# A vision tower on one core: the first stage's order by table piece, empty rows in three transfers, and PE's other order in the image steps

## Chip, cores and metric

One core of a Trainium2 chip. The time is the device time of one execution in microseconds (us), median of three runs. All three runs of the kernel before lie between 3657.6 and 3659.5.

## What is computed

The reference, cut to what matters (H is 12 heads, E is 192, V is 50257):

```python
h = patches(x) @ W.T + b                        # 64 images, 196 tokens, hidden 192
xn = layernorm(layernorm(h)) * ln_w
avg_wte = mean(wte, axis=0)                     # over 50257 rows
Q = xn * W_qk                                   # one vector per head, 12 heads
attn = softmax(causal(Q @ Q.T / sqrt(192)))
out = attn @ (xn - avg_wte) * 1/(1..196)
h = h + concat_heads(out) @ W_o.T
# then a mixture of 8 experts, top 2, capacity 3920 rows each
xf = layernorm(h); w, top = top2(softmax(xf @ gate_w.T))
buf[expert, place] = xf                         # rows in order of tokens, empty rows where none
y = buf + w2 @ (silu(g) * u),  g, u = w13 @ (rmsnorm(2 * buf) * norm_w)
out = h + w * y[both choices]
```

## The kernel before

The program is written by hand for five engines with semaphores between them; each engine runs its instructions in the order of the text. It has three parts.

**First stage.** The mean of `wte` needs 38.6 MB. The table comes in 28 pieces (`WCHUNKS`) of 14 x 128 rows and a rest of 81 rows, through the three slots of `stream`; piece k goes to slot k mod 3. Every third piece (k mod 3 = 2) is summed by PE, with matmuls by ones (L503); the other two by DVE (`wte_rows`, L947), whose partial sums PE adds into the same PSUM bank (L509). SP issues piece k when piece k - 3 has been summed (`load_wte`, L380). Beside that the stage prepares weights. **W_o** is 18 parts: PE turns a part (L520), ACT copies the high half (L778), DVE makes the low half (L954). The first expert's FFN weights are eight **units**: three DMAs into `r13` and `r2` (L389, L391, L393, `load_unit`), PE turns `r13` (L551, L552), ACT and DVE make high and low parts (L783, L962), then the same for `r2` (L556, L788, L969). On PE all W_o parts come with pieces 0 to 5, three per piece, and a unit before every second piece from 6 on. On SP W_o's DMAs (L414) stand after pieces 0 to 2, and the unit loads stand between the pieces. SP also loads X, the pixels of an image, in six DMAs (L371), and ACT aligns them in nine copies (L803). After the last piece and the average, PE computes the first token groups of image 0 (`tok`, L578).

**Image steps.** `over_steps` runs step -1 to step 65. A step has 12 slots, one per head of the image `at`: the scores (L596), which DVE reduces to a maximum (L987), ACT exponentiates (L842), and POOL scales (L1286); PE turns them four slots later (`turn`, L604), ACT and DVE write `PT` (L830, L1009); every second slot PE multiplies by V (`sum_v`, L617 to L627), ACT and DVE write `OT` (L848, L850, L1168, L1171), and one slot later PE projects with W_o (`project`, L640). Numbers are kept as a high and a low f16 part, so DVE and ACT each have a pass for every product. In the same slots the next images' tokens are computed in 11 groups (`tok`; the last group of an image is in slot 3), the next image's `xn` is turned (L667, slot 9, copied by ACT at L863 and L864 and its low part by DVE at L1092), the previous image's `xf` is turned (L693, L696, slot 10, copied by ACT at L868 and L869 in slot 11), and two images back are routed and written. Both turns use the PSUM bank `pSTG`. ACT aligns image at + 3 in slots 3 to 11; its first copy waits for X and for the token group of slot 3:

```python
if n == 0:
    sc.wait_ge(x_in, 96 * (at.t + 1))
    wait(sc, tok_done, at.t - 1)
```

**Experts.** 64 chunks of 490 rows, gathered from `BUF` in DRAM. Rows of `BUF` that no token takes must hold the empty row, so SP first writes 64 chunks of it (L429): 22 DMAs at the start of step -1, 22 in step 0, 20 in step 1, each time behind the X loads of that step. POOL waits for all of them in slot 11 of step 1 before its first scatter.

Of the kernel before, what the change touches and what calls it, by code (L numbers as in the profile page):

```python
# [24 lines left out]
IMAGES, CH, SIDE, PATCH = 64, 3, 224, 16  # L25
GRID = SIDE // PATCH
TOK = GRID * GRID
R = TOK // 2
# [28 lines left out]
WROWS = 14  # L57
WCHUNKS = VOCAB // 128 // WROWS
# [32 lines left out]
def build(nc, x, tok_W, tok_b, ln_w, W_qk, W_o, wte, gate_w, w13, w2, norm_w, out):  # L91
    ctx = ExitStack()
    with ctx:
# [265 lines left out]

        @block.sync  # L360
        def _(sp):
# [21 lines left out]
            def load_unit(v, pc, i, e):  # L383

                if not (isinstance(v, int) and v < 2):
                    wait_first(sp, u13_done, v - 1)
                    wait_first(sp, u2_done, v - 1)
                rows13 = w13[bass.ds(e, 1), bass.ds((2 * i + pc) * 128, 128), :]
                sp.dma_start(r13[:, pc, 0:E], rows13.rearrange("o p e -> (o p) e")).then_inc(r13_in[pc], 16)  # L389
                rows13 = w13[bass.ds(e, 1), bass.ds((2 * i + pc) * 128, 128), 128:E]  # L390
                sp.dma_start(r13[:, pc, E:256], rows13.rearrange("o p e -> (o p) e")).then_inc(r13_in[pc], 16)  # L391
                block2 = w2[bass.ds(e, 1), pc * 96:pc * 96 + 96, bass.ds(i * 128, 128)]
                sp.dma_start(r2[:, pc, :], block2.rearrange("o p h -> (o p) h")).then_inc(r13_in[pc], 16)  # L393
# [12 lines left out]
            load_wte(0)  # L406
            load_wte(1)
            load_wte(2)
            sp.wait_ge(pt_done, 17)

            for r, lo, hi in ((raw, 0, 128), (raw2, 128, E)):
                src = W_o[lo:hi, :].rearrange("p (h e) -> p h e", h=HEADS)
                for col, a, b in ((0, 0, 128), (HEADS * 128, 128, E)):
                    sp.dma_start(r[:, col:col + HEADS * (b - a)].rearrange("p (h e) -> p h e", h=HEADS), src[:, :, a:b]  # L414
                                 ).then_inc(wo_in, 16)
            for k in range(3, WCHUNKS):
                v = (k - PAIRS - 3) // 2
                if (k - PAIRS) % 2 and 0 <= v < PER_EXPERT:
                    load_unit(v, v % 2, v // 2, 0)
                load_wte(k)  # L420
                if k == WCHUNKS // 2:
                    load_x(At(0, 1))
            sp.wait_ge(w_red, dve_sums(WCHUNKS - 3) + 1)
            sp.dma_start(stream[0:WREST, WCHUNKS % 3, 0:E], wte[WCHUNKS * WROWS * 128:VOCAB, :]).then_inc(w_in[WCHUNKS % 3], 16)
            sp.wait_ge(fill_ready, 1)

            def empty_slots(first, last):
                for k in range(first, last):
                    sp.dma_start(BUF[k * CHUNK:(k + 1) * CHUNK, :].rearrange("(p r) c -> p r c", p=R), empty[:]  # L429
                                 ).then_inc(empty_out, 16)  # L430

            def step(at, nxt, main, prev, prev2):
# [4 lines left out]
                if isinstance(at.t, int) and at.t < 2:  # L437

                    third = -(-CHUNKS // 3)
                    empty_slots((at.t + 1) * third, min((at.t + 2) * third, CHUNKS))  # L440
# [35 lines left out]
        def _(pe):  # L476
# [35 lines left out]
            pe.wait_ge(wo_in, 64)  # L512
            for q in range(PAIRS):
                for k in range(3):
                    n = 3 * q + k
                    pe.wait_ge(pt_dve, n) if n >= 2 else pe.wait_ge(pt_act, 10)
                    bank = banks[:, n % 2, 0:E]
                    for r, lo, hi in ((raw, 0, 128), (raw2, 128, E)):
                        part = 2 * q + k if k < 2 else HEADS + q
                        mm = pe.transpose(bank[:, lo:hi], r[:, part * 128:part * 128 + 128], id32[0:hi - lo, 0:hi - lo])  # L520
                    mm.then_inc(pt_done, 1)
                wte_sum(q)
# [34 lines left out]


            for k in range(PAIRS, WCHUNKS):
                v = (k - PAIRS) // 2  # L560
                if (k - PAIRS) % 2 == 0 and v < PER_EXPERT:
                    unit13(v, v % 2)
                    unit2(v, v % 2)
                wte_sum(k)
            pe.wait_ge(w_in[WCHUNKS % 3], 16 * (WCHUNKS // 3 + 1))
            pe.matmul(pSTG[0:R, 0:E], ones32[0:WREST, :], stream[0:WREST, WCHUNKS % 3, 0:E], start=False, stop=True, skip_group_check=True).then_inc(w_sum, 1)
# [79 lines left out]
            def step(at, nxt, main, prev, prev2):  # L646
                for s in range(HEADS):
# [21 lines left out]
                    q = (s - 7) // 2  # L669
                    if s % 2 and (main if q >= 0 else prev):  # L670
                        project(at.shift(q // PAIRS), q % PAIRS)
                    if nxt and s < 4:
                        tok(at.shift(1), s)
                    if nxt and s > 4 and not (isinstance(at.t, int) and at.t + 2 >= IMAGES):
                        tok(at.shift(2), s)
                    if prev2 and s == 5:

                        a = at.shift(-2)
# [19 lines left out]
                    if prev2 and s == 0:  # L698
# [705 lines left out]
```

## Time and profile before

| what | value |
|---|---|
| median of three runs | 3659.09 us |
| the profiled execution | 3655.57 us |
| its span | 3653.8 us |
| granted clock of TensorE, mean | 0.977 |
| busy share: PE, DVE, ACT, POOL | 93%, 79%, 73%, 61% |
| HBM traffic | 63 GB/s over the span |

The profiled execution is one run, 3.5 us under the median. The span is the time between its first and last instruction. A busy share is an average over the three parts, which differ: it does not tell what bounds any of them. The granted clock is in shares of full speed; of its two levels, 1.2 and 2.4 GHz, 0.5 and 1.00 are the readings.

### The profile page before, as it was taken

Reading aid. Unit: us, or ns where it says so; the run is one execution under the profiler, and the core shown is the slowest. Engines: PE = TensorE matmul, PEld = TensorE weight load, DVE = VectorE, ACT = ScalarE, POOL = GpSimd, SP = SyncE. Lnnn points to the kernel's source line nnn. Section 1 sums busy time; section 2 is a strip of 40 time slices with the busy share of each in tenths; the row PEclk is TensorE's granted clock in tenths of the full one; section 3 lists DMA queues with packets and bytes.
Section 4 is the critical chain, followed back from the end, with each engine's and each line's share of the span. In section 5 each row is a group of like instructions: output and inputs, shape, how many; then the busy total and the mean of one; then the engine's idle time right before and its main releaser. Section 6 shows DMA issues by size and latency. Waiting matters only on the chain.

```text
span 3653.8 us, 97707 instructions
## 1 busy us (share of the span) xinstructions
PE 3404.2 (93%) x34016; PEld 2918.9 (80%) x34016; DVE 2894.0 (79%) x10984; ACT 2671.1 (73%) x8160; POOL 2219.2 (61%) x4002
## 2 busy tenths in 40 slices
PE   4479999999999999999999999999996999999998
PEld 2259999999999999999999999999984666666665
DVE  4459999999999999999999999999994454544543
ACT  1048888888888888888888888888873555555554
POOL 1025666666666666666666666666664667666666
PEclk8689999999999999999999999999998999999999
DMA  6584112112112112112112112112102344434433
GB/s 210 206 290 127 37 44 49 38 42 50 37 40 53 38 39 53 38 39 54 38 38 54 38 38 55 37 37 55 25 16 57 64 68 71 68 65 66 67 55 39
DMA packets 275937, 231.50 MB, mean 63 GB/s; under 512 B 86281, under 2 KB 261818, under 8 KB 271866
## 3 DMA queue, kind: packets, MB, share of 16 engines
q1 hardware_dynamic: 180218, 185.84, 18.9%
q0 software_dynamic: 95232, 39.41, 7.4%
q8 instruction: 275, 4.51, 0.5%
q14 instruction: 212, 1.74, 0.2%
HBM read 151.57 MB, written 77.97 MB: 63 GB/s over the span
## 4 chain that ended last, share of the span: by engine, by line
PE 51%; DVE 33%; issue 7%; POOL 3%; ACT 3%; DMA 2%; SPq 1%; DVEq 0%; POOLq 0%; ACTq 0%
PE banks L532 13%; PE banks L640 8%; PE banks L735 6%; PE banks L596 6%; DVE PT L1009 5%; DVE L L1001 5%; DVE banks L987 4%; PE banks L578 4%; DVE L L998 3%; PE banks L604 3%; PE banks L624 2%; PE banks L617 2%; DVE OT L1168 2%; DVE OT L1171 2%; POOL out L1374 1%
## 5 line engine op out<-in xcount | busy, mean ns | idle before, releaser
L1286 POOL TENSOR_SCALAR P<-P,rinv,nreg 98x98 f32<-98x98 f32 (+1 forms) x1536 | 824.3, 545 | 680.6 <-DVE rinv L1026 674.4
L640 PE MATMUL banks<-wo,OT 128*98 128x192 f16 x6912 | 636.9, 247 | 20.6 <-DVE OT L1171 20.1
L842 ACT ACTIVATE P<-banks,nm 98x98 f32<-98x98 f32 (+1 forms) x1536 | 569.9, 378 | 115.1 <-DVE nm L987 114.3
L1374 POOL DMA_INDIRECT out<-stream,desti x256 | 484.8, 1894 | 260.3 <-ACT stream L923 184.4
L596 PE MATMUL banks<-XT,L 128*98 128x98 f16 (+1 forms) x7680 | 627.6, 229 | 1.6 <-DVE L L1001 1.1
L823 ACT ACTIVATE L<-xT,q 128x196 f16<-128x196 f32 x1536 | 617.7, 452 | 9.3
L640 PEld LDWEIGHTS banks<-wo,OT 128*98 128x98 f16 x6912 | 583.5, 124 | 35.0 <-DVE OT L1171 34.8
L532 PE MATMUL banks<-zT,w13t 128*128 128x490 f16 x2560 | 566.7, 370 | 12.6 <-DVE w2t L969 11.6
L578 PE MATMUL banks<-wtok,X 96*98 96x192 f32 x2048 | 544.6, 375 | 0.7 <-DVE hbuf L1070 0.7
L596 PEld LDWEIGHTS banks<-XT,L 128*98 128x98 f16 x7680 | 518.0, 126 | 2.7 <-DVE L L1001 2.6
L532 PEld LDWEIGHTS banks<-zT,w13t 128*128 128x128 f16 x2560 | 242.9, 97 | 249.9 <-issue 15.3
L1195 DVE TENSOR_TENSOR raw<-banks,raw 128x490 f32<-128x490 f32 x256 | 171.2, 669 | 335.8 <-ACT raw L883 327.9
L987 DVE CUSTOM_DVE_ANT_0 banks<-banks,mask 98x98 f32<-98x98 f32 (+1 forms) x1536 | 434.9, 324 | 0.2 <-issue 0.2
L578 PEld LDWEIGHTS banks<-wtok,X 96*98 96x98 f32 x2048 | 430.2, 274 | 1.5 <-issue 1.0
L803 ACT ACTIVATE X<-X 32x560 f32<-32x560 f32 (+1 forms) x576 | 367.1, 637 | 79.8 <-PE banks L578 62.1
L1001 DVE SCALAR_TENSOR_TENSOR L<-xT,q,L 64x196 f16<-64x196 f32 x768 | 407.5, 531 | 11.1
L830 ACT ACTIVATE PT<-banks 98x294 f16<-98x294 f32 x768 | 309.5, 403 | 117.3 <-PE banks L604 117.0
L1009 DVE TENSOR_TENSOR PT<-banks,PT 98x294 f16<-98x294 f32 x768 | 356.9, 465 | 27.0 <-ACT PT L830 3.3
L998 DVE SCALAR_TENSOR_TENSOR L<-xT,q,L 128x196 f16<-128x196 f32 x768 | 327.9, 427 | 46.7 <-ACT L L823 44.7
L604 PE MATMUL banks<-id,P 98*98 98x98 f32 x2304 | 327.0, 251 | 24.9 <-DVE PT L1009 22.5
L1345 POOL DMA_INDIRECT BUF<-zrow,sloti x256 | 265.8, 1038 | 95.8 <-issue 95.5
L624 PE MATMUL banks<-PT,V 98*128 98x196 f16 x2304 | 306.9, 247 | 0.0
(198 smaller groups left out, 6556.1 us busy)
## 6 DMA issues: line engine op xcount, KB each, us to landing
X<-x SPq DMA_DIRECT2D x384, 189.0 KB, 4.0
stream<-L_attn_wte SPq DMA_DIRECT2D x28, 1344.0 KB, 8.0
BUF<-empty SPq DMA_DIRECT2D x64, 375.2 KB
rows<-BUF SPq DMA_DIRECT2D x64, 294.0 KB
out<-hout SPq DMA_DIRECT2D x64, 147.0 KB
r<-L_ffn_w SPq DMA_DIRECT2D x64, 96.0 KB, 2.1
rows<-BUF SPq DMA_DIRECT2D x64, 81.2 KB
BUF<-zrow,sloti POOLq DMA_INDIRECT x256, 2.6
```

Source lines behind the costliest of these rows:

```text
L532: mm = pe.matmul(o, w13t[:, pe_, w, col:col + 128], zT[:, pc, z, :], start=(n == 0), stop=(n == 4))
L578: mm = pe.matmul(pACC[0:R, half * E:half * E + E], xtok[:, at.par, R * half:R * half + R, q], wtok[:, q, :], start=(q == 0), stop=(q == 7))
L596: mm = pe.matmul(o, Lh[:, lp, s], XT[:, at.par, part, ab, 0:cols], start=(n == 0), stop=(n == 4))
L640: mm = pe.matmul(o, OT[:, p, op, k, R * half:R * half + R], wo[:, wp, 3 * q + k, :], start=(q == 0 and half == 0 and k == 0 and (op, wp) = ...
L823: sc.activation(L[:, h % 3, k, :], xT[:, at.par, ab, :], ACT.Copy, scale=q2[:, ab, h:h + 1]).then_inc(lhi, 1)
L842: sc.activation(P[:, h % 4, cols], banks[0:R, h % 2, cols], ACT.Exp, bias=nm[:, h % 2, half:half + 1], scale=-1.0, accum_out=sums[:, h % 4 ...
L987: top_of = ve.tensor_tensor_reduce(out=o, in0=o, in1=mask[:, R - R * half:TOK], scale=-SC, scalar=3e38, op0=ALU.add, op1=ALU.min, accum_ou ...
L998: ve.scalar_tensor_tensor(out=Lh[:, 1, :], in0=xT[:, at.par, 0, :], scalar=q2[:, 0, h:h + 1], in1=Lh[:, 0, :], op0=ALU.mult, op1=ALU.subtract)
L1001: ve.scalar_tensor_tensor(out=Lh[64:128, 2, :], in0=xT[64:128, at.par, 1, :], scalar=q2[64:128, 1, h:h + 1], in1=Lh[64:128, 2, :], op0=ALU ...
L1009: ve.tensor_tensor(PT[:, (h // 2) % 2, 1, h % 2, :], pT[0:R, 0:3 * R], PT[:, (h // 2) % 2, 0, h % 2, :], ALU.subtract).then_inc(pt_lo, 1)
L1286: po.tensor_scalar(P[:, h % 4, cols], P[:, h % 4, cols], rinv[:, h % 4, half:half + 1], nreg[:, half:half + 1], ALU.mult, ALU.mult).then_i ...
L1374: po.indirect_dma_start(res, bass.IndirectOffsetOnAxis(ap=desti[0:size, pc, m, :], axis=0), yout[0:size, pc, m, :], None, bounds_check=N - ...
```

## The change

In the first stage each table piece is loaded on its own, without a block of three ahead. The units 0 and 1 are loaded by SP ahead of the pieces, units 2 to 7 by ACT's queue, each after ACT has finished the unit two before. W_o's DMAs stand after piece 4. With each piece goes one preparation step: a unit for pieces 0 to 7, a W_o part for 8 to 25. The first seven token groups of image 0 go with pieces 21 to 27. The empty rows are three DMAs, of 22, 22 and 20 chunks, issued by ACT as the first thing of steps -1, 0 and 1. In the image steps PE computes the token group ahead of the projection, and turns `xf` in slot 11, behind the scores, instead of at the end of slot 10.

```diff
+        def unit_loads(eng, pc, i, e):
+            rows13 = w13[bass.ds(e, 1), bass.ds((2 * i + pc) * 128, 128), :]
+            eng.dma_start(r13[:, pc, 0:E], rows13.rearrange("o p e -> (o p) e")).then_inc(r13_in[pc], 16)
...
@@ sync @@
             load_x(At(0, 0))
-            load_wte(0)
-            load_wte(1)
-            load_wte(2)
-            sp.wait_ge(pt_done, 17)
...
-            for k in range(3, WCHUNKS):
-                v = (k - PAIRS - 3) // 2
-                if (k - PAIRS) % 2 and 0 <= v < PER_EXPERT:
-                    load_unit(v, v % 2, v // 2, 0)
+            unit_loads(sp, 0, 0, 0)
+            unit_loads(sp, 1, 0, 0)
+            for k in range(WCHUNKS):
                 load_wte(k)
+                if k == 4:
+                    sp.wait_ge(pt_done, 17)
...
-            sp.wait_ge(fill_ready, 1)
-
-            def empty_slots(first, last):
-                for k in range(first, last):
-                    sp.dma_start(BUF[k * CHUNK:(k + 1) * CHUNK, :].rearrange("(p r) c -> p r c", p=R), empty[:]
-                                 ).then_inc(empty_out, 16)
@@ tensor @@
+                    if prev and s == 11:
...
                         mm.then_inc(ftp_done, 1)
+                    if nxt and s < 4:
+                        tok(at.shift(1), s)
+                    if nxt and s > 4 and not (isinstance(at.t, int) and at.t + 2 >= IMAGES):
+                        tok(at.shift(2), s)
+                    q = (s - 7) // 2
+                    if s % 2 and (main if q >= 0 else prev):
+                        project(at.shift(q // PAIRS), q % PAIRS)
...
-            pe.wait_ge(u2_lo, PER_EXPERT)
-            for s in TOK_SLOTS[:-4]:
-                tok(At(0, 0), s)
+            for k in range(WCHUNKS):
+                if k < PER_EXPERT:
+                    unit13(k, k % 2)
+                    unit2(k, k % 2)
+                elif k < PER_EXPERT + 3 * PAIRS:
+                    wo_part(k - PER_EXPERT)
+                wte_sum(k)
+                n = k - (WCHUNKS - len(TOK_SLOTS[:-4]))
+                if n >= 0:
+                    tok(At(0, 0), TOK_SLOTS[n])
@@ scalar @@
-            for n in range(9):
-                align(At(0, 0), n)
             for v in range(PER_EXPERT):
                 unit13(v, 0, v, 0)
                 unit2(v, v % 2, 0, v // 2)
+                if v + 2 < PER_EXPERT:
+                    unit_loads(sc, v % 2, v // 2 + 1, 0)
+            for n in range(9):
+                align(At(0, 0), n)
+            for n in range(3 * PAIRS):
+                sc.wait_ge(pt_done, 18 + n)
+                sc.activation(wo[:, 0, n, :], banks[:, n % 2, 0:E], ACT.Copy, scale=WOS).then_inc(pt_act, 1)
...
+            sc.wait_ge(fill_ready, 1)
+            def fill(first, last):
+                dst = BUF[first * CHUNK:last * CHUNK, :].rearrange("(k p r) c -> p k (r c)", p=R, r=5)
+                src = empty[:].rearrange("p (o r) c -> p o (r c)", o=1).to_broadcast([R, last - first, 5 * ROW])
+                sc.dma_start(dst, src).then_inc(empty_out, 16)
...
             def step(at, nxt, main, prev, prev2):
+                if at.t < 2:
+                    third = -(-CHUNKS // FILLS)
+                    fill((at.t + 1) * third, min((at.t + 2) * third, CHUNKS))
@@ vector @@
-            for v in range(PER_EXPERT):
-                unit13(v, 0, v, 0)
-                unit2(v, v % 2, 0, v // 2)
-                for _ in range(2):
-                    wte_rows()
-            while wte_next[0] < WCHUNKS:
+            for k in range(WCHUNKS):
                 wte_rows()
+                n = k - PER_EXPERT
+                if k < PER_EXPERT:
+                    unit13(k, 0, k, 0)
+                    unit2(k, k % 2, 0, k // 2)
+                elif n < 3 * PAIRS:
+                    ve.wait_ge(pt_act, 11 + n)
...
```

The first place is PE's work from the first sum on. Before, three W_o parts (L520, two matmuls each) go with the first piece's sum (L509):

```order
L520 MATMUL banks<-id,raw 128x128
L520 MATMUL banks<-id,raw 128x64
L520 MATMUL banks<-id,raw 128x128
L520 MATMUL banks<-id,raw 128x64
L520 MATMUL banks<-id,raw 128x128
L520 MATMUL banks<-id,raw 128x64
L509 MATMUL banks<-wpart,ones 98x192
```

In the change the pieces 1, 2 and 3 have a unit each (L540 and L541 turn `r13`, L545 turns `r2`; L498 is the sum of a DVE piece, L492 that of a PE piece):

```order
L540 MATMUL banks<-id,r 128x128
L541 MATMUL banks<-id,r 128x128
L545 MATMUL banks<-id,r 128x96
L498 MATMUL banks<-wpart,ones 98x192
L540 MATMUL banks<-id,r 128x128
L541 MATMUL banks<-id,r 128x128
L545 MATMUL banks<-id,r 128x96
L492 MATMUL banks<-stream,ones 98x384 x7
L540 MATMUL banks<-id,r 128x128
L541 MATMUL banks<-id,r 128x128
L545 MATMUL banks<-id,r 128x96
L498 MATMUL banks<-wpart,ones 98x192
```

So the units moved ahead of W_o, and each stands directly before the sum of its piece.

The second place is PE in slots 10 and 11 of an image step. Before, from the scores of slot 10 to the last token group (L578) of slot 11:

```order
L596 MATMUL banks<-XT,L 98x98 x5
L596 MATMUL banks<-XT,L 98x196 x5
L578 MATMUL banks<-wtok,X 98x192
L693 MATMUL banks<-id,xf 128x98 x2
L696 MATMUL banks<-id,xf 64x98 x2
L604 MATMUL banks<-id,P 98x98 x3
L596 MATMUL banks<-XT,L 98x98 x5
L596 MATMUL banks<-XT,L 98x196 x5
L640 MATMUL banks<-wo,OT 98x192 x18
L578 MATMUL banks<-wtok,X 98x192
```

In the change:

```order
L575 MATMUL banks<-XT,L 98x98 x5
L575 MATMUL banks<-XT,L 98x196 x5
L557 MATMUL banks<-wtok,X 98x192
L583 MATMUL banks<-id,P 98x98 x3
L575 MATMUL banks<-XT,L 98x98 x5
L575 MATMUL banks<-XT,L 98x196 x5
L656 MATMUL banks<-id,xf 128x98 x2
L659 MATMUL banks<-id,xf 64x98 x2
L557 MATMUL banks<-wtok,X 98x192
L619 MATMUL banks<-wo,OT 98x192 x18
```

The turns of `xf` (L693, L696, now L656, L659) moved behind turn and scores of slot 11, and the token group (now L557) ahead of the projection (now L619).

The third place is ACT in step -1 and at the start of step 0, in the change:

```order
L803 ACTIVATE avg<-banks 98x192
L812 DMA BUF<-empty 98x22x980
L788 ACTIVATE X<-X 32x14x40 x2
```

```order
L820 ACTIVATE L<-xT,q 128x196 x2
L788 ACTIVATE X<-X 32x14x40
L812 DMA BUF<-empty 98x22x980
L820 ACTIVATE L<-xT,q 128x196 x4
L842 ACTIVATE P,sums<-banks,nm 98x98
```

A fill now stands on ACT ahead of the aligned copies of step -1 (L788), and ahead of the L parts (L820) and the first exponential (L842) of step 0; SP has only X loads there.

## Rows read from the trace of the kernel before

**Rows 1.** The page: busy us, share of the span and instructions of each engine.

```profile
PE 3404.2 (93%) x34016; PEld 2918.9 (80%) x34016; DVE 2894.0 (79%) x10984; ACT 2671.1 (73%) x8160; POOL 2219.2 (61%) x4002
```

**Rows 2.** Busy time by stage: stretch, length, each engine, clock, DMA share, GB/s.

```profile
80.00:190.00 110.00, 48.92 (x118) 24.37 (x116) 53.35 (x34) 12.62 (x33) 0.00 (x0) 0.65 0.54 196
340.00:2650.00 2310.00, 2251.77 (x25008) 2114.08 (x25006) 2175.69 (x9178) 1988.75 (x6530) 1488.89 (x3056) 1.00 0.18 43
```

**Rows 3.** Waits, 0 to 216 us: waiter, releaser, total us, times, longest.

```profile
PE banks L551 <- DMA r<-L_ffn_w: 55.0, 8, 11.8
```

**Rows 4.** In order of time, PE and DVE, one unit: start, us, instruction, idle before.

```profile
86.66 0.48 PE L551 MATMUL banks<-id,r 128*128 128x128 f32 x1 [3.37 <-DMA r<-L_ffn_w]
...
88.04 0.61 DVE L962 SCALAR_TENSOR_TENSOR w13t<-banks,nwT,w13t 128x128 f16<-128x128 f32 x2 [0.62 <-ACT w13t L783]
...
89.44 0.26 DVE L969 SCALAR_TENSOR_TENSOR w2t<-banks,w2t 128x96 f16<-128x96 f32 x1 [0.79 <-ACT w2t L788]
89.62 4.71 DVE L947 TENSOR_REDUCE wpart<-stream 128x192 f32<-128x2688 f32 x1
```

**Rows 5.** In order of time, PE in the first stage.

```profile
44.37 0.78 PE L520 MATMUL banks<-id,raw 128*128 128x128 f32 x2 [3.55 <-DVE wo L954]
...
88.92 6.75 PE L503 MATMUL banks<-stream,ones 128*98 128x384 f32 x14
...
192.99 7.67 PE L503 MATMUL banks<-stream,ones 128*98 128x384 f32 x14 [5.23 <-DMA stream<-L_attn_wte]
...
206.52 6.03 PE L503 MATMUL banks<-stream,ones 128*98 128x384 f32 x14
...
215.59 7.46 PE L578 MATMUL banks<-wtok,X 96*98 96x192 f32 x32
```

**Rows 6.** The loads of the table pieces (L380), from issue to landing.

```profile
DMA to landing us min/median/max: 5.6/8.0/15.3
```

**Rows 7.** In order of time, SP's DMA issues: start, us of issue, instruction.

```profile
20.35 7.05 SPq L414 DMA_DIRECT2D raw<-L_attn_W_o  x4
...
209.79 18.33 SPq L429 DMA_DIRECT2D BUF<-empty  x22
233.32 6.10 SPq L371 DMA_DIRECT2D X<-x  x6
239.46 27.74 SPq L429 DMA_DIRECT2D BUF<-empty  x22
```

**Rows 8.** In order of time, ACT's aligned copies in steps -1 and 0.

```profile
223.16 4.54 ACT L803 ACTIVATE X<-X 32x560 f32<-32x560 f32 x7 [7.04 <-PE banks L578]
...
245.11 0.67 ACT L803 ACTIVATE X<-X 32x560 f32<-32x560 f32 x1 [5.25 <-DMA X<-x]
```

**Rows 9.** PE's waits from 230 to 2700 us.

```profile
PE banks L693 <- DVE XT L1092: 32.0, 61, 1.0
PE banks L604 <- DVE PT L1009: 21.0, 65, 6.8
PE banks L640 <- DVE OT L1171: 16.3, 61, 1.0
```

**Rows 10.** In order of time, one image step, PE, then ACT, then DVE.

```profile
1483.79 0.36 PE L693 MATMUL banks<-id,xf 98*128 98x98 f32 x2 [0.52 <-DVE XT L1092]
...
1484.40 0.81 PE L596 MATMUL banks<-XT,L 128*98 128x98 f16 x10
...
1503.57 1.69 PE L640 MATMUL banks<-wo,OT 128*98 128x192 f16 x18 [0.25 <-DVE OT L1171]
...
1487.15 0.33 ACT L868 ACTIVATE xfT<-banks 128x196 f32<-128x196 f32 x1
...
1499.68 0.67 ACT L803 ACTIVATE X<-X 32x560 f32<-32x560 f32 x1 [0.91 <-PE banks L578]
...
1496.45 0.57 DVE L1168 SCALAR_TENSOR_TENSOR OT<-banks,OT 128x392 f16<-128x392 f32 x1 [0.71 <-ACT OT L850]
...
1500.73 0.42 DVE L998 SCALAR_TENSOR_TENSOR L<-xT,q,L 128x196 f16<-128x196 f32 x1 [0.62 <-ACT L L823]
```

More of the change, by code:

```diff
@@ L57 @@
 WROWS = 14
+FILLS = 3
 WCHUNKS = VOCAB // 128 // WROWS
@@ L383, in load_unit @@
             def load_unit(v, pc, i, e):
[L385 to L393, printed above, removed]
+                wait_first(sp, u13_done, v - 1)
+                wait_first(sp, u2_done, v - 1)
+                unit_loads(sp, pc, i, e)
             sp.dma_start(small[0:EXPERTS, 0, 0:E], gate_w).then_inc(small_in, 16)
@@ L436, in step @@
                         load_x(a)
-                if isinstance(at.t, int) and at.t < 2:
-                    third = -(-CHUNKS // 3)
-                    empty_slots((at.t + 1) * third, min((at.t + 2) * third, CHUNKS))
                 if prev2:
@@ L509, in wte_sum, with wo_part @@
                     pe.matmul(pSTG[0:R, 0:E], ones32[:], wpart[:, n % 2, :], start=(n == 0), stop=False, skip_group_check=True).then_inc(w_sum, 1)
[L512 to L522, printed above, removed]
+            def wo_part(n):
+                if n == 0:
+                    pe.wait_ge(wo_in, 64)
+                q, k = n // 3, n % 3
+                pe.wait_ge(pt_dve, n) if n >= 2 else pe.wait_ge(pt_act, 10)
+                bank = banks[:, n % 2, 0:E]
+                for r, lo, hi in ((raw, 0, 128), (raw2, 128, E)):
+                    part = 2 * q + k if k < 2 else HEADS + q
+                    mm = pe.transpose(bank[:, lo:hi], r[:, part * 128:part * 128 + 128], id32[0:hi - lo, 0:hi - lo])
+                mm.then_inc(pt_done, 1)
             def gu(c_count, pc, pe_, k):
@@ L556, in unit2 @@
                 pe.transpose(prep[:, 0:96], r2[:, pc, :], id32[0:96, 0:96]).then_inc(u2_done, 1)
[L559 to L566, printed above, removed]
             def tok(at, s):
@@ L697, in step @@
                         mm.then_inc(ftp_done, 1)
+                    if nxt and s < 4:
[5 more added lines that the diff above has]
+                        project(at.shift(q // PAIRS), q % PAIRS)
+                    if prev2 and s == 5:
+                        a = at.shift(-2)
+                        pe.wait_ge(both_done, a.t + 1)
+                        pe.matmul(pSTG[0:R, CU:CU + 8], before[:], both[:, 0, :], start=True, stop=True)
+                        pe.matmul(pSTG[0:R, CU + 8:CU + 16], before[:], both[:, 1, :], start=True, stop=False)
+                        pe.matmul(pSTG[0:R, CU + 8:CU + 16], ones16[:], both[:, 0, :], start=False, stop=True)
+                        pe.matmul(pSTG[0:R, CU + 16:CU + 24], ones16[:], both[:, 0, :], start=True, stop=False)
+                        pe.matmul(pSTG[0:R, CU + 16:CU + 24], ones16[:], both[:, 1, :], start=False, stop=True).then_inc(cu_done, 1)
                     if prev2 and s == 0:
@@ L706, in step @@
                         mm.then_inc(lg_done, 1)
-            pe.wait_ge(u2_lo, PER_EXPERT)
-            for s in TOK_SLOTS[:-4]:
-                tok(At(0, 0), s)
+            for k in range(WCHUNKS):
[8 more added lines that the diff above has]
+                    tok(At(0, 0), TOK_SLOTS[n])
+            pe.wait_ge(w_in[WCHUNKS % 3], 16 * (WCHUNKS // 3 + 1))
+            pe.matmul(pSTG[0:R, 0:E], ones32[0:WREST, :], stream[0:WREST, WCHUNKS % 3, 0:E], start=False, stop=True, skip_group_check=True).then_inc(w_sum, 1)
             over_steps(pe, step)
@@ L775, in _ @@
                 sc.activation(wtok[:, q, :], banks[0:96, q % 2, 0:E], ACT.Copy).then_inc(pt_act, 1)
-            for n in range(3 * PAIRS):
-                sc.wait_ge(pt_done, 18 + n)
-                sc.activation(wo[:, 0, n, :], banks[:, n % 2, 0:E], ACT.Copy, scale=WOS).then_inc(pt_act, 1)
             def unit13(v, pe_, blk, e):
```

42 lines of the change are left out of this document (12 added, 30 removed).

## The prediction

> **What bounds the kernel now.** I read the page's busy times first, then busy times by stage, then PE's waits in the long stage, then each engine in order of time for one stretch of the first stage and one image step, and last SP's issues.
>
> The page shows PE busy for 93% of the span [rows 1]. By stage that splits in two. From 340 to 2650 us (60 image steps of 38.5 us) PE is busy 2251.8 of 2310 us at granted clock 1.00, and DVE 2175.7; so PE bounds that stage, with 58.2 us idle, 0.97 us per step. From 80 to 190 us PE is busy 48.9 of 110 us, DVE 53.4, and DMA moves 196 GB/s at a share of 0.54, so neither engine nor transfers are full and the stage is a chain of waits [rows 2]. The two stages need different arguments.
>
> **First stage.** The chain of waits there has a name. PE stood 55.0 us in eight waits for the FFN weight unit (the `r13` and `r2` tiles) [rows 3]. SP issues everything in one queue, so a unit stands behind a table piece that itself waits for a free slot of `stream`.
>
> **The change, stage one.** One preparation step now goes with each table piece: a unit for pieces 0 to 7, a W_o part for 8 to 25. Costs of a step, each from one instance:
> - A unit from PE's first transpose to DVE's last low part: 86.66 to 89.70, 3.05 us. From DVE's first low part it is 1.66. A DVE sum of a piece is 4.7 [rows 4].
> - PE's own piece is 14 records of about 7 us (7.67 and 6.03 in two instances, at clocks mostly near the lower of the two levels: the mean granted is 0.65 in 80 to 190 us). I take 7.0. A W_o part on PE is 0.78 [rows 2, 5].
>
> Pieces 0 to 7, along DVE: a DVE piece 4.7 + 1.66 = 6.3; a PE piece only its unit, 3.05; the DVE piece behind a PE piece waits until PE has left its 7 us, 7.0 - 0.7 + 3.05 = 9.35. So 6.3, 6.3, 3.05, 9.35, 6.3, 3.05, 9.35, 6.3 = 50.0. The first sum began at 18.3; six small DMAs go ahead of it, at 0.4 to 0.5 each of issue 0 to 2.7 us, I take 1.5. ACT's three issues per unit lie under DVE's sum, except at the two PE pieces, where I add 0.5 each. So piece 8 starts on PE at 19.8 + 50.0 + 1.0 + 0.8 = 71.6, where it was 88.9 [rows 5].
>
> Pieces 8 to 26 are six cycles of three. On PE: own piece 7.0; W_o part, copy and low part before DVE can begin its second sum, 1.9; that sum 4.7; then sum matmul and next W_o part 1.3: 14.9. Landing: a piece lands 5.6 us after its issue when alone, 8.0 in the median [rows 6]; PE's slot is refilled within 7.0 + 5.6 = 12.6, but the next DVE slot stands behind it and comes some 0.3 late. So 15.2 a cycle. The nearest row is the old kernel's own last cycle without units, 192.99 to 206.52, 13.5 us; the old mean is (206.5 - 88.9)/6 = 19.6 [rows 5]. New: 71.6 + 6 x 15.2 = 162.8. To this come: ACT's nine aligned copies of image 0 (seven took 4.54 us, so nine 5.8) now ahead of the first W_o copy, of which 2.4 are not covered by PE's piece; the six X loads of image 1 on SP (4 to 6 us of issue) ahead of piece 15, 4 us; and the token matmuls of image 0 now in the loop, 12 of the 16 pairs of records, 32 records in 7.46 us, so 0.47 each, of which about seven pairs are not under DVE's sum, 3.3 us [rows 5, 7, 8]. Piece 26 starts at 172.5 and the stage ends 8 us later (its 7.0 and the last two small sums), at 180.5 where it was 215.6: -35 us. The 12 pairs no longer follow it: -5.6 us. Ends: with 13.5 a cycle and none of the extras -61; with the old 19.6 a cycle -14. W_o's four loads hold SP 7 us [rows 7], but they stand after piece 4, and piece 5 waits for PE's first piece anyway, so I cost them at nothing; without that cover it is 7 us once.
>
> **The change, empty rows.** Before, SP issued 64 DMAs of 375 KB, 22 of them in 18.3 us and 22 in 27.7: far above the 0.4 us of a plain issue, so SP was held by the transfers' pace. X's loads for step 0 stood behind the first lot, and ACT waited 5.25 us for them [rows 7, 8]. Now ACT issues three DMAs, each of 22 x 375 KB, at the start of steps -1, 0 and 1, in front of its work for that step. No row shows such a DMA. From below: issue costs 0.6 and X comes in time, -5. From above: ACT is held as long as SP was. It has 7 us free at step -1, so (18.3 - 7) + 27.7 + 20 x 1.26 = 64, less 5, +59. The nearest row is W_o's: four DMAs of 768 to 1536 rows each, where an old fill had 98 and the new ones have 2156, were issued in 7.05 us together, so a DMA of many rows can be handed over before it is done. I take +5: ACT is not held, but X of steps 0 and 1 is issued at the same moment as a fill and comes about 5 us late each time, against 5.25 once before. POOL's wait for the fills is in slot 11 of step 1, some 35 us after the last issue; three fills need about 70 us from the end of stage one, and that slot lies 85 us behind it. The row alone leaves room for a gain, the 5 us of ACT's wait that SP's busy queue caused: then the sum would be 3560. The Trainium skill, DMA: Bandwidth & Descriptors, section Issuing engines are not separate DMA queues, says that DMAs of SP and ACT run on the same 16 engines and interleave, and that a second issuer only saves issue time. By that rule the X loads gain nothing from the move, and the sum is at least 3565.
>
> **The change, PE's other order.** PE's waits of the long stage are three [rows 9]: for XT's low part before the xf transposes, 32.0 us in 61; for PT's low part before the turn, 21.0, of which one of 6.8 is ACT's X wait above, so 14.2; for OT's low part before the projection, 16.3. Sum 62.5, 1.02 per step. One step shows how they hang together [rows 10]:
> - In slot 3 the projection (about 1.5 us) stood in front of the last token group. ACT waited 0.91 for that group, so its L came late, DVE waited 0.62 for L, and PE waited 0.22 (14.2/64) and 0.25 for DVE in the next slots. With the token group first, it ends 1.5 earlier and ACT does not wait. In slot 5 the token matmuls (1.2 us) also cover the OT wait.
> - In slot 10 PE waited 0.52 for XT. The four xf transposes now stand behind turn and scores of slot 11, about 1.2 us later: covered. ACT reaches its copy of them at 1487.15, well after.
>
> What is late next is DVE. A step without PE's idle time is 37.5 us, and DVE's busy time is 36.3 of it. DVE has 2.24 us idle per step now, 0.71 of it in slot 2 and the 0.62 above; taking the 0.62 away and cutting the 0.71 to about 0.35 is just what 37.5 needs. So most of it, not all, is to be had: 0.87 x 61 = -53 us. Ends: 0, if DVE gives it all back, and -62.5.
>
> **Sum.** -35 - 5.6 - 53 + 5 = -89. The profiled execution took 3655.6, so 3567; the median of the runs shown stands 3.5 above it, so 3570.
>
> **The rivals.**
> - Fills hold ACT, or X behind them, for half of the upper bound, some 35 us more than I took. For it: SP's issue of a fill took 0.83 us in the first lot and 1.26 in the second, so it was held [rows 7]. Against it: the quick W_o issues. 3605, to 3624 at worst. Chance 0.18.
> - The engines take turns between fill and X. 22 fills of 98 rows are some 135 rows per engine, issued in 27.7 us, so 0.2 us a row; X has 84 per engine, and if one fill row goes with each, X needs 17 us where it took 11.8 (issued from 233.3, used at 245.1). That is 5 us more of ACT's wait in step 0, and the same 10 us wait in step 1: 15 net, not 5. 3580. Against it: the rows of X are small, and may go several at a time. Chance 0.08. This is how the same page of the Trainium skill, section Queues, rings and completion order, tells of it: an engine goes round the rows of its issuers, a whole packet at a time.
> - DVE becomes the bound in the long stage: the stalls move to slots 8 to 11, where DVE has no idle time, and a third of the gain is left, 18 us in place of 53. For it: 94% busy. Against: DVE has waits of its own to give. 3605. Chance 0.12.
> - Stage one stays bound by the order of landings: the cycle stays 19.6 us, that is, the change does not do what it says there. 3597. Against it: the old 13.5 us cycle. Chance 0.05.
> - PE's clock rises in stage one, as it is busy some 10 of 15.2 us there and not 48.9 of 110: 14 records at twice the pace, 4.5 us a piece, and 2.5 us less a cycle. 3555. Chance 0.08.
> - Slower than before: the xf transposes in slot 11 come too late for ACT's copy, which has L, PT and the exponentials of the next heads behind it. PE would be at slot 11 at 1483.27, and needs 0.61 for turn and transposes and 0.81 for the scores, so 1484.7; ACT's copy starts at 1487.15, a lead of 2.4 us [rows 10]. Each us beyond it costs 61 us over the steps, so it decides from 1.5 us beyond, 89/61. For 2 us beyond: 3570 + 122 = 3692. Nothing in the rows points to it. Chance 0.02.
>
> **How the numbers follow.** The forecast has 0.47: 3570, its own range 3550 to 3590. The 80% range takes in the faster clock with the best landings (3535) and the 3580 case and the two 3605 cases with a margin, to 3615. A difference under 0.2% (7 us) is about what these runs cannot tell from none. For no gain at all, terms worth 89 us must all fail: 0.02 for the same, 0.03 slower, 0.95 faster.
>
> **What would show it.** Stage one ends near 180 us, PE's waits for `r` are near zero, and PE's pieces start 15 us apart. In the long stage the xf transposes no longer wait for XT, ACT's wait for the token group is gone, and the step is 37.6 us; right if PE is idle under 0.3 us per step. Fills: three issues on ACT; any long one, or an ACT wait for X over 6 us in steps 0 or 1, is the first rival. A step of 38.2 or more with DVE waits in slots 8 to 11 is the second. The whole is wrong if stage one ends after 200 us or the step stays at 38.5.

## The result, and the profile after

The changed kernel takes 3593.55 us in the median (3590.4 to 3595.8, four runs), where the kernel before takes 3658.63 beside it. The ratio is 0.9822, 95% interval 0.9805 to 0.9839: 65 us faster. 3570 was forecast, in a range of 3535 to 3615. The profiled execution took 3595.8 us, the longest of the four.

The page, and busy time by stage (stretch, length, PE, PEld, DVE, ACT, POOL, granted clock, DMA share, GB/s), as in [rows 1, 2]:

```profile
PE 3392.9 (94%) x34016; PEld 2914.3 (81%) x34016; DVE 2895.2 (81%) x10984; ACT 2682.7 (75%) x8160; POOL 2230.7 (62%) x4002
```

```profile
80.00:190.00 110.00, 70.61 (x226) 42.04 (x224) 70.89 (x44) 20.80 (x44) 4.74 (x12) 0.76 0.79 280
...
340.00:2600.00 2260.00, 2248.70 (x25038) 2113.42 (x25037) 2180.17 (x9192) 1999.62 (x6533) 1502.62 (x3066) 1.00 0.18 44
```

In the long stage PE is now idle 11.3 of 2260 us, 0.5%, where it was 2.5%. In 80 to 190 us the transfers run at 280 GB/s and not 196; part of that stretch is already image steps.

Where the time went is read best by one event in each step, PE's transposes of `xn`. They start at these times, before (L667):

```profile
229.39 0.76 PE L667 MATMUL banks<-id,xn 98*128 98x98 f32 x4 [2.02 <-POOL xn L1315]
...
299.81 0.50 PE L667 MATMUL banks<-id,xn 98*128 98x98 f32 x4
```

and after (L646), for steps -1, 0 and 1:

```profile
181.02 0.56 PE L646 MATMUL banks<-id,xn 98*128 98x98 f32 x4 [2.02 <-POOL xn L1310]
...
232.65 0.50 PE L646 MATMUL banks<-id,xn 98*128 98x98 f32 x4
...
292.34 0.50 PE L646 MATMUL banks<-id,xn 98*128 98x98 f32 x4
```

The last ones are at 2693.9 before and 2632.6 after. So three terms come out:

| stretch | before | after | gain (-) | predicted |
|---|---|---|---|---|
| start to `xn` of step -1 | 229.4 | 181.0 | -48.4 | -40.6 |
| step -1 to step 1 (the fills) | 70.4 | 111.3 | +40.9 | +5 |
| step 1 to the last, 61 steps | 2394.1 | 2340.3 | -53.8 | -53 |
| the rest, to the end | 959.9 | 961.4 | +1.5 | 0 |

The sum is -59.8, the difference of the two spans. The second row is off by 36 us and the first by 8; the other two are near what was predicted. ACT in steps -1 and 0, in order of time (start, us, instruction, idle before), shows it, as in [rows 8]:

```profile
173.29 0.59 ACTq L812 DMA_DIRECT2D BUF<-empty  x1
174.76 4.55 ACT L788 ACTIVATE X<-X 32x560 f32<-32x560 f32 x7 [1.20 <-PE banks L557]
...
182.15 7.89 ACTq L812 DMA_DIRECT2D BUF<-empty  x1
...
190.09 1.50 ACT L820 ACTIVATE L<-xT,q 128x196 f16<-128x196 f32 x4 [5.38 <-issue]
...
215.34 0.67 ACT L788 ACTIVATE X<-X 32x560 f32<-32x560 f32 x1 [18.88 <-DMA X<-x]
```

The first fill is issued in 0.59 us. The second is issued nine us later, while the first is under way, and holds ACT for 7.89 us; L (L820) waits 5.38 for nothing but this issue. Then X of step 0 comes 18.88 us late. In step 1 X is late again, and its six loads again took long to issue, 12.92 us:

```profile
273.70 0.67 ACT L788 ACTIVATE X<-X 32x560 f32<-32x560 f32 x1 [22.30 <-DMA X<-x]
```

SP's issue of the X of step 0, and the DMA queues from 183 to 215 us (q10 is ACT's with the fills, q1 SP's with X; packets, MB, share of 16 engines), show why:

```profile
184.74 12.77 SPq L381 DMA_DIRECT2D X<-x  x6
```

```profile
q10 hardware_dynamic: 2326, 9.06, 80.3%
q1 hardware_dynamic: 1440, 1.16, 11.1%
```

Six X loads, issued in 3.8 to 4.3 us where no fill is under way, took 12.8 us to issue and landed at 215.3, 30.6 us after the first issue. In that time 2326 packets of the fills went, 1.6 for each of SP's. X moved 1.2 MB and waited for 9.

The first stage: the wait for the unit of piece 5, and PE's own pieces from 8 to 26 (L492):

```profile
57.41 0.48 PE L540 MATMUL banks<-id,r 128*128 128x128 f32 x1 [7.07 <-DMA r<-L_ffn_w]
...
76.40 6.14 PE L492 MATMUL banks<-stream,ones 128*98 128x384 f32 x14
...
93.00 6.38 PE L492 MATMUL banks<-stream,ones 128*98 128x384 f32 x14
...
106.46 6.47 PE L492 MATMUL banks<-stream,ones 128*98 128x384 f32 x14
...
124.64 5.92 PE L492 MATMUL banks<-stream,ones 128*98 128x384 f32 x14
...
137.64 6.24 PE L492 MATMUL banks<-stream,ones 128*98 128x384 f32 x14
...
152.28 5.75 PE L492 MATMUL banks<-stream,ones 128*98 128x384 f32 x14
...
165.84 5.75 PE L492 MATMUL banks<-stream,ones 128*98 128x384 f32 x14
```

Piece 8 starts at 76.4 (71.6 predicted; the wait of 7.07 is in it), piece 26 at 165.8 (172.5), a mean of 14.9 us a cycle. The six cycles differ: 16.6, 13.5, 18.2, 13.0, 14.6 and 13.6 us. In two of them DVE waits long, for a W_o part that ACT copies only after its nine aligned copies, and for the piece that SP issues behind the X loads:

```profile
81.79 0.36 DVE L972 SCALAR_TENSOR_TENSOR wo<-banks,wo 128x192 f16<-128x192 f32 x1 [5.90 <-ACT wo L799]
...
113.70 4.65 DVE L947 TENSOR_REDUCE wpart<-stream 128x192 f32<-128x2688 f32 x1 [6.41 <-DMA stream<-L_attn_wte]
```

The last two cycles have the token groups in them. The two cycles with none of these extras take 13.5 and 13.0 us. PE's waits from 230 to 2700 us, as in [rows 9]:

```profile
PE banks L583 <- DVE PT L1004: 25.9, 18, 21.3
PE banks L619 <- DVE OT L1166: 4.8, 4, 1.7
PE banks L656 <- DVE xf L1045: 3.5, 1, 3.5
```

The three waits that the prediction named are nearly gone. Of the 25.9, 21.3 is X of step 1 once more.

### The profile page after: what moved, and what is told of

It reads as the page before. It is cut to its first block, busy times and chain, and to the rows that moved or that the text cites. A ratio compares the mean times of both kernels' runs of the same rounds, so it can differ in the third digit from the quotient of the medians.

```text
span 3594.0 us, 97639 instructions
## 1 busy us (share of the span) xinstructions
PE 3392.9 (94%) x34016; PEld 2914.3 (81%) x34016; DVE 2895.2 (81%) x10984; ACT 2682.7 (75%) x8160; POOL 2230.7 (62%) x4002
## 4 chain that ended last, share of the span: by engine, by line
PE 64%; DVE 18%; POOL 7%; issue 5%; ACT 3%; DMA 2%; SPq 1%; ACTq 0%; POOLq 0%; DVEq 0%
PE banks L521 13%; PE banks L619 10%; PE banks L575 8%; PE banks L723 6%; PE banks L557 6%; PE banks L583 5%; PE banks L603 4%; PE banks L596 4%; DVE L L996 3%; DVE PT L1004 3%; DVE banks L982 2%; PE banks L606 2%; PE banks L598 2%; POOL out L1369 2%; DVE L L993 1%
## 5 line engine op out<-in xcount | busy, mean ns | idle before, releaser
L1281 POOL TENSOR_SCALAR P<-P,rinv,nreg 98x98 f32<-98x98 f32 (+1 forms) x1536 | 835.9, 552 | 655.9 <-DVE rinv L1021 649.5
L842 ACT ACTIVATE P<-banks,nm 98x98 f32<-98x98 f32 (+1 forms) x1536 | 572.0, 378 | 166.9 <-DVE nm L982 160.2
L619 PE MATMUL banks<-wo,OT 128*98 128x192 f16 x6912 | 636.0, 246 | 5.3 <-DVE OT L1166 4.8
L820 ACT ACTIVATE L<-xT,q 128x196 f16<-128x196 f32 x1536 | 617.7, 452 | 14.7 <-issue 5.4
L619 PEld LDWEIGHTS banks<-wo,OT 128*98 128x98 f16 x6912 | 610.9, 125 | 21.2 <-DVE OT L1166 6.5
L557 PE MATMUL banks<-wtok,X 96*98 96x192 f32 x2048 | 545.5, 375 | 0.7 <-DVE hbuf L1065 0.7
L557 PEld LDWEIGHTS banks<-wtok,X 96*98 96x98 f32 x2048 | 429.9, 273 | 1.9 <-issue 1.3
L996 DVE SCALAR_TENSOR_TENSOR L<-xT,q,L 64x196 f16<-64x196 f32 x768 | 416.8, 543 | 11.1
L788 ACT ACTIVATE X<-X 32x560 f32<-32x560 f32 (+1 forms) x576 | 366.1, 636 | 54.9 <-DMA X<-x 41.2
```

Source lines behind the costliest of these rows:

```text
L557: mm = pe.matmul(pACC[0:R, half * E:half * E + E], xtok[:, at.par, R * half:R * half + R, q], wtok[:, q, :], start=(q == 0), stop=(q == 7))
L619: mm = pe.matmul(o, OT[:, p, op, k, R * half:R * half + R], wo[:, wp, 3 * q + k, :], start=(q == 0 and half == 0 and k == 0 and (op, wp) = ...
L820: sc.activation(L[:, h % 3, k, :], xT[:, at.par, ab, :], ACT.Copy, scale=q2[:, ab, h:h + 1]).then_inc(lhi, 1)
L842: sc.activation(P[:, h % 4, cols], banks[0:R, h % 2, cols], ACT.Exp, bias=nm[:, h % 2, half:half + 1], scale=-1.0, accum_out=sums[:, h % 4 ...
L996: ve.scalar_tensor_tensor(out=Lh[64:128, 2, :], in0=xT[64:128, at.par, 1, :], scalar=q2[64:128, 1, h:h + 1], in1=Lh[64:128, 2, :], op0=ALU ...
L1281: po.tensor_scalar(P[:, h % 4, cols], P[:, h % 4, cols], rinv[:, h % 4, half:half + 1], nreg[:, half:half + 1], ALU.mult, ALU.mult).then_i ...
```

## Experiments

Each kernel ran beside the kernel before on the same chip; the ratios are to that. Differences between kernels of different calls are taken from the ratios, times 3657.

### The fills

Theory A, formed from the profile after: the three large fills on ACT cost steps 0 and 1 some 41 us. The rival: any place for them costs that, as there is only so much room.

**e1, the 64 small fills back on SP, all else changed.**

```diff
+            def empty_slots(first, last):
+                for k in range(first, last):
+                    sp.dma_start(BUF[k * CHUNK:(k + 1) * CHUNK, :].rearrange("(p r) c -> p r c", p=R), empty[:]
+                                 ).then_inc(empty_out, 16)
...
-                if at.t < 2:
-                    third = -(-CHUNKS // FILLS)
-                    fill((at.t + 1) * third, min((at.t + 2) * third, CHUNKS))
```

> The changed kernel with the empty rows written as before: 64 DMAs on SP, behind the X loads of steps -1, 0 and 1. Theory A (the three large fills on ACT are what steps 0 and 1 lose, by X loads that come 19 and 22 us late and by ACT's 5 us at the second issue): ACT's wait for X falls from 41 us to 5 to 10, and the time is 35 to 41 us under the changed kernel, 3553 to 3558. Rival B (the steps lose it to the amount of transfers, wherever they are issued from, since stage one now ends 40 us earlier and its own transfers stand closer): the time stays within 10 us of 3593.

Measured: 3561.1, ratio 0.9742 (0.9726 to 0.9758), 29 us under the changed kernel by the ratios (32.5 by the medians). ACT's waits for DMAs from 160 to 420 us:

```profile
ACT X L798 <- DMA X<-x: 16.5, 1, 16.5
```

One wait and no second, so theory A stands in the main and rival B, which allowed 10 us, falls. But the wait is 16.5 us, not 5 to 10, and the gain is 3 to 6 us short of the band. The step -1 to step 1 stretch is 80.6 us, against 70.4 in the kernel before with the same 64 DMAs. That is what is left of rival B: SP took 27.5 us to issue the first 22 fills, and X went out right behind them at 193.4, with no gap, where the kernel before had 5 us between the two. A likely reason, not tested by itself, is that image 0's token groups are already done, so step -1 is shorter and 22 fills no longer fit into it.

**e2, three large fills, issued by SP behind each step's X loads.**

```diff
+                sp.dma_start(dst, src).then_inc(empty_out, 16)
...
+                if isinstance(at.t, int) and at.t < 2:
+                    third = -(-CHUNKS // FILLS)
+                    fill((at.t + 1) * third, min((at.t + 2) * third, CHUNKS))
...
-                sc.dma_start(dst, src).then_inc(empty_out, 16)
```

> The changed kernel with its three large fills issued by SP, each behind the X loads of its step. Theory A1 (X is late because the engines take turns between ACT's fill rows and SP's X rows): in one queue X of step 0 stands behind the rest of the first fill only, and ahead of the second, so ACT waits some 9 us in step 0 and little in step 1; 3560 to 3570. Rival A2 (a large fill that is being handed over blocks every later issue, from SP or ACT): X of step 0 is as late as before, 15 us or more, and ACT's own 5 us at the second issue are gone; 3580 to 3590.

Measured: 3559.8, ratio 0.9740 (0.9724 to 0.9756), the same as with 64. SP's issues, in order of time:

```profile
170.40 0.59 SPq L431 DMA_DIRECT2D BUF<-empty  x1
184.11 16.20 SPq L381 DMA_DIRECT2D X<-x  x6
200.35 0.58 SPq L431 DMA_DIRECT2D BUF<-empty  x1
230.81 4.61 SPq L381 DMA_DIRECT2D X<-x  x6
```

The time is at the edge of A1's band, and step 1 has no wait. Step 0 waits 15.2 us, more than its 9: X's issue itself took 16.2 us in the same queue, behind the first fill, which is what rival A2 says of one queue. A2's sum fails, since on SP only X is held, and once. Whether X is late because the engines take turns or because its issue is held, no run here separates. So the size of a DMA is not the point (three or 64 make no difference on SP); it is what stands beside it and what stands behind it.

**e3, four fills of 8, 20, 20 and 16 chunks on ACT, in slot 3, behind the copy that shows X is there.**

```diff
-FILLS = 3
+FILLS = 4
+FILL_AT = [0, 8, 28, 48, 64]
...
-                if at.t < 2:
-                    third = -(-CHUNKS // FILLS)
-                    fill((at.t + 1) * third, min((at.t + 2) * third, CHUNKS))
...
                             align(a, s - 3)
+                    if s == 3 and at.t < 3:
+                        fill(FILL_AT[at.t + 1], FILL_AT[at.t + 2])
...
-                    if isinstance(at.t, int) and at.t == 1 and s == 11:
+                    if isinstance(at.t, int) and at.t == 2 and s == 9:
```

> The changed kernel with four fills of 8, 20, 20 and 16 chunks on ACT, issued in slot 3 of steps -1 to 2 behind the aligned copy that shows X has landed; POOL waits for them in slot 9 of step 2. Theory A: each fill is over before the next X loads are issued in slot 11, ACT waits for X under 3 us in all, and the time is about 44 us under the changed kernel, 3545 to 3553. Rival B: no more than 10 us faster. Rival C (an ACT issue of a fill holds ACT by itself, for 5 to 8 us each time): 3560 to 3570.

Measured: 3546.7, ratio 0.9702 (0.9686 to 0.9718), 47 us under the changed kernel (44 by the ratios). ACT in step 0:

```profile
169.21 0.59 ACTq L813 DMA_DIRECT2D BUF<-empty  x1
...
186.68 0.67 ACT L789 ACTIVATE X<-X 32x560 f32<-32x560 f32 x1 [1.00 <-DMA X<-x]
186.69 0.34 ACTq L813 DMA_DIRECT2D BUF<-empty  x1
```

ACT waits 1.00 us for X in all, an issue takes 0.34 to 0.59 us, and step -1 to step 1 is 64.1 us. The same bytes on the same queue of the same engine cost next to nothing at another place (POOL waits 2.2 us once for the last fill), so theory A is shown, and rivals B and C fall. The edit also cuts the fills smaller and lets POOL wait later; that was not tried apart from the place.

### PE's order

**e4, the kernel before with PE's new order alone** (the part of the diff under tensor from `if prev and s == 11` to `project`).

> The kernel before with nothing but PE's other order of the image steps. Theory A (the order is worth what PE's waits were, 0.87 us in each of 61 steps): 50 to 55 us faster than before, 3604 to 3609, PE's waits of the long stage nearly gone. Rival D (part of the shorter step of the changed kernel comes from the first stage or the fills): 30 us or less.

Measured: 3600.1, ratio 0.9845 (0.9829 to 0.9861), 57 us faster. PE's waits from 340 to 2600 us come to 1.6 us:

```profile
PE banks L604 <- DVE PT L1009: 0.9, 4, 0.3
PE banks L604 <- POOL P L1286: 0.7, 2, 0.4
```

The order alone is worth its whole term, and the first stage has no part in it: the 61 steps take 2340.2 us here and 2340.3 in the changed kernel.

**e5, the changed kernel with the xf transposes back in slot 10.**

```diff
-                    if prev and s == 11:
+                    if prev and s == 10:
```

(and the block again behind the projection)

> The changed kernel with the xf transposes back at the end of slot 10; the token group stays ahead of the projection. Theory A (the waits of slots 4 and 5 come from ACT's late L, which the token group's place alone cures; the XT wait needs the transposes' place): PE waits for XT again, 0.3 to 0.5 us in each of 61 steps, so 20 to 30 us slower than the changed kernel, 3613 to 3624. Rival E (with DVE 0.6 us earlier XT is there in time anyway): within 6 us of 3593.

Measured: 3612.0, ratio 0.9876 (0.9860 to 0.9893): 20 us slower than the changed kernel by the ratios. PE waits again, and only there:

```profile
PE banks L672 <- DVE XT L1087: 30.2, 58, 0.8
```

**e6, the changed kernel with the projection ahead of the token group.**

```diff
+                    q = (s - 7) // 2
+                    if s % 2 and (main if q >= 0 else prev):
+                        project(at.shift(q // PAIRS), q % PAIRS)
                     if nxt and s < 4:
                         tok(at.shift(1), s)
...
-                    q = (s - 7) // 2
-                    if s % 2 and (main if q >= 0 else prev):
-                        project(at.shift(q // PAIRS), q % PAIRS)
```

> The changed kernel with the projection ahead of the token group again; the xf transposes stay in slot 11. Theory A: ACT's wait for the token group in slot 3 is back, and with it PE's 0.22 and 0.25 us in slots 4 and 5, so 25 to 32 us slower than the changed kernel, 3618 to 3626. Rival E (one of the two edits gives it all, since either gives DVE time): within 6 us of 3593.

Measured: 3619.9, ratio 0.9905 (0.9888 to 0.9921): 30 us slower by the ratios. The chain that starts with ACT in slot 3 is there in full, ACT, then DVE, then PE twice, over 58 steps:

```profile
ACT X L788 <- PE banks L557: 53.1, 58, 0.9
...
DVE L L993 <- ACT L L820: 36.3, 58, 0.6
...
PE banks L619 <- DVE OT L1166: 14.8, 58, 0.3
PE banks L583 <- DVE PT L1004: 13.3, 60, 0.3
```

Both edits are needed, and they nearly add up: 20 + 30 against 57 of the order as a whole, and in the traces the 61 steps are 21.8 us (e5) and 31.0 us (e6) longer than in the changed kernel, against 53.8 for both. Rival E falls in both. In e5 the XT wait is 0.52 us per step as it was [rows 10], but its 30.2 us cost only 21.8: why a third of the wait is not in the time stays open. In e6 the 53.1 us of ACT become 36.3 of DVE and 28.1 of PE on the way.

DVE's waits from 340 to 2600 us show where its own time came from, first in the kernel before, then in the changed kernel:

```profile
DVE OT L1168 <- ACT OT L850: 42.2, 59, 0.9
DVE L L998 <- ACT L L823: 36.4, 58, 0.6
```

```profile
DVE OT L1163 <- ACT OT L850: 20.1, 60, 0.4
```

### The first stage

**e7, e3 with two W_o parts ahead of each PE piece and none with the next.**

```diff
                 elif k < PER_EXPERT + 3 * PAIRS:
-                    wo_part(k - PER_EXPERT)
+                    if k % 3:
+                        wo_part(k - PER_EXPERT)
+                    if k % 3 == 2:
+                        wo_part(k - PER_EXPERT + 1)
```

> The kernel with fills in slot 3, with two W_o parts ahead of each piece of PE in the first stage and none with the next piece, so that DVE's low part does not wait until PE has left its piece. Theory F (the cycle of 13 to 15 us is PE's piece, then DVE's sum, one after the other, by this wait): the six cycles fall to about 12.6 us (PE's 7.0 and a landing of 5.6), 5 to 12 us faster than 3547. Rival G (transfers set the cycle): within 4 us of 3547.

Measured: 3551.3, ratio 0.9714 (0.9698 to 0.9731), not separable from e3 and no gain. Theory F falls; rival G allowed 4 us either way, which is about what was measured, but e7 does not show that it is the transfers. From 80 to 165 us, first e3, then e7:

```profile
80.00:165.00 85.00, 54.72 (x158) 30.38 (x159) 61.33 (x30) 11.03 (x25) 0.00 (x0) 0.74 0.79 291
```

```profile
80.00:165.00 85.00, 57.00 (x149) 30.54 (x150) 57.43 (x29) 10.35 (x25) 0.00 (x0) 0.72 0.77 287
```

DVE does less in the stretch, and PE is busy longer with fewer records. Of PE's seven pieces from 8 on, the mean rose from 5.95 to 7.17 us, at granted clocks of 0.80 and 0.66 within the pieces, and DVE's wait for landings from 14.6 to 24.3 us over the stage. So DVE waits at the next landing for what it no longer waits for at W_o's parts. By the program's order that is because the piece behind PE's is issued only once PE has left its slot.

**e8, e7 with W_o's DMAs behind piece 7.**

```diff
-                if k == 4:
+                if k == 7:
```

> The kernel before this one with W_o's four DMAs behind table piece 7, not 4. Theory H (PE's 7 us wait for the unit of piece 5 comes from taking turns with table rows, 22 unit rows per engine beside rows of 10.5 KB, and not from W_o): the wait stays, and the time is within 4 us of the kernel with W_o behind piece 4. Rival I (W_o's rows held the unit up): the wait goes, 5 to 7 us faster.

Measured: 3543.7, ratio 0.9693 (0.9677 to 0.9709), 7.5 us under e7. **e9 is the same edit on e3**, with e3 once more beside it as **e11**, five rounds each.

> The kernel with fills in slot 3, with W_o's four DMAs behind table piece 7, not 4, and nothing else changed. If the 3 to 7 us that W_o's later place seemed to give beside two parts per piece are real: 3539 to 3543, 3 to 7 us under the same kernel with W_o behind piece 4. If they were scatter of the first stage: within 2 us of it.

> The kernel with fills in slot 3 and W_o behind piece 4 once more, beside the two above on the same chip: 3544 to 3549, what it was.

Measured: e9 3541.5, ratio 0.9688 (0.9675 to 0.9701); e11 3546.7, ratio 0.9703 (0.9689 to 0.9716). The intervals of the ratios overlap, but the runs do not except at one end (3540.9 to 3543.7 against 3543.6 to 3549.7), and e8 had it too. In all eight profiles with the changed first stage and W_o behind piece 4 the unit of piece 5 comes late: by 2.4 to 2.8 us in four (e1, e3, e6, e7) and by 6.3 to 7.1 in four (the changed kernel, e2, e5, e11). So the wait differs by 4 us between executions of one kernel, as e3 and e11 are. It moves the stage: `xn` of step -1 starts at 175.4 in e3 and at 180.2 in e11. With W_o behind piece 7 it is 2.0 (e8), 1.7 (e9) and 0.5 us (e10). The wait in e11, then in e9:

```profile
PE banks L541 <- DMA r<-L_ffn_w: 6.5, 1, 6.5
```

```profile
PE banks L541 <- DMA r<-L_ffn_w: 1.7, 2, 1.3
```

So theory H falls: W_o's loads were in the way of that unit, worth 5 us, likely, not certain. Whether its 4608 short rows or SP's time for them did it, no run separates.

**e10, e9 with PE's pieces loaded by POOL's queue**, so that no DVE piece stands behind one of PE on SP.

```diff
+            for k in range(2, WCHUNKS, 3):
+                if k >= 3:
+                    po.wait_ge(w_pe, k // 3)
+                n = WROWS * 128
+                po.dma_start(stream[:, k % 3, :], wte[k * n:(k + 1) * n, :].rearrange("(p r) e -> p (r e)", p=128)
+                             ).then_inc(w_in[k % 3], 16)
```

> The kernel before this one with PE's table pieces (every third) loaded by POOL's queue. Theory J (the cycle of the first stage is set by SP's order: a DVE piece whose slot is free stands behind a PE piece whose slot is not): DVE's waits for table pieces nearly go, the cycle falls by 1 to 2 us, 6 to 12 us faster. Rival K (transfers, or the alternation of PE's piece and DVE's sum, set it): within 4 us, or slower by POOL's slower issue.

Measured: 3548.9, ratio 0.9709 (0.9696 to 0.9722), 7.4 us slower than e9. Waits for landed pieces from 15 to 172 us, first e9, then e10:

```profile
DVE wpart L947 <- DMA stream<-L_attn_wte: 14.5, 4, 6.5
...
PE banks L493 <- DMA stream<-L_attn_wte: 1.4, 1, 1.4
```

```profile
PE banks L494 <- DMA stream<-L_attn_wte: 7.6, 6, 3.3
...
DVE wpart L948 <- DMA stream<-L_attn_wte: 5.6, 1, 5.6
```

DVE's waits fall, as J says, and PE gets its own in their place: POOL's pieces land 8.0 us after their issue in the median, SP's 6.2. The time goes up, so J falls as the bound, and rival K, which allowed a loss by POOL's slower issue, fits. What would shorten the cycle stays open: neither the W_o wait (e7) nor SP's order (e10) does it alone, and three slots may be too few, which was not tried.

## Why the prediction came out as it did

- **Stage one, predicted -35 and -5.6, measured -48.4.** That units off SP's queue and one step per piece free the stage was right (PE's wait for units fell from 55.0 to 7.1 us), and so was the chain of a cycle: PE's piece, W_o part, DVE's sum, sum matmul. Two of its sizes were off, in opposite directions, so it is in part luck that the stage came out only 8 us from the sum. The pieces 0 to 7 took 5 us longer, with the 7.07 us wait for a unit in them. The bare cycle, put at 15.2 us, took 13.5 and 13.0. The second of these is 5.9 for PE's piece, 1.0 to DVE's sum, 4.6 for the sum and 1.5 to the next piece, where 7.0, 1.9, 4.7 and 1.3 were put, and 0.3 for a landing. The extras were sized right: 9.7 us predicted, some 10 measured (89.4 for the six cycles, less six times 13.2). The mean of 14.9 us is near the predicted 15.2 only because it has the extras inside, which the prediction added on top. The lower end of the prediction, from the old 13.5 us cycle, was the better row for it. W_o's loads, costed at nothing, were likely part of the 7 us (e8, e9).
- **Fills, predicted +5, measured +40.9.** This is the step that failed. It said that ACT is not held and X comes 5 us late twice. ACT was held 5.4 us at one issue, and X came 18.9 and 22.3 us late. The first rival had the size (35 us more) and the place, and its sign, a wait for X over 6 us, was there; it was given 0.18. What misled was the nearest row: SP's quick W_o issues show that a DMA of many rows is handed over quickly (7.05 us for four) when no large transfer is under way; the second fill and X are issued when one is. The rival of turns counted 84 rows per engine with one fill row each, 17 us; the trace has 1.6 fill packets for each of SP's, and 30.6 us. The Trainium skill, DMA: Bandwidth & Descriptors, section Queues, rings and completion order, tells of DMA engines that go round the queues they have work for, a whole packet at a time. The trace agrees with turns, since both queues moved in the same 32 us, and not with even turns of single rows. The section Issuing engines are not separate DMA queues says that a second issuer saves only the time of issuing. The runs agree that it gained X nothing: with the same three fills in SP's own queue (e2) X was late once, by 15.2 us, and the kernel 30 us faster. But here the issue time itself was not saved, as ACT was held 7.89 us.
- **PE's order, predicted -53, measured -53.8, and -57 alone.** The mechanism held at each link (e4 to e6), and so did what was said to be late next. DVE's wait for L (0.62 per step) is gone, and that for OT fell from 0.7 to 0.34 per step, where 0.35 was said. PE is idle 0.19 us per step, and the second rival (DVE gives a third) fell. One reading was wrong: a step was 39.2 us long and not 38.5 (2394.1/61), since 2310 us hold 59 steps. The term used the waits' sum, so this did not reach it; but the signs to look for, a step of 37.6 or of 38.5, stand about 0.7 too low. The new step is 38.4.
- **Faster clock in stage one** came in part. PE's seven pieces from 8 on took 6.1 us in the mean at a granted clock of 0.78 within them, where they took 7.0 at 0.68 before; the rival had 4.5. That is about half of the 2 us that a bare cycle is shorter than was put.
- **The slower rival** fell: the xf transposes never held ACT's copy.

Predicted 3570, measured 3593.6, 23.6 more, outside the forecast's own 3550 to 3590 and inside the 80% range: stage one gave 7.8 more than its term, the fills cost 35.9 more, order and rest came to 0.7 more; against that, the medians lie 65 us apart where the two spans lie 59.8 apart.

## What to carry to other kernels

A large transfer that nobody waits for is not free. Ask which small, urgent load is issued while it runs, and issue the large one right behind the proof that the small one has landed; here that was worth 44 to 47 us, about as much as the whole new first stage. Where PE bounds a stage, look at what stands between a product and the engine that waits for it: two moves of independent work took PE's idle time from 2.5% to 0.5%. In a loop with few buffers a wait that is taken away can come back at the next landing (e7, e10). And a mean over unlike cycles can agree with a prediction whose parts do not: read the cycles one by one.

## What the runs showed of the hardware

- While a fill of 8.4 MB was under way on ACT's queue, each of SP's X loads took about 2.1 us to issue (12.77 us for six) in place of 0.65, and a second fill 7.89 us in place of 0.59.
- In one queue the same X loads took 16.2 us to issue 14 us behind a fill (e2), and 4.6 us 30 us behind the next one.
- PE's pieces of 14 records took 5.7 to 7.8 us in the new first stage, and the time goes with the granted clock within them: 5.95 us at 0.80 in e3, 6.51 at 0.73 in e11, which is the same kernel, and 7.17 at 0.66 in e7 (means of seven pieces). Why the clock differs, no run shows.
